# Moving twelve scalings of expert weights from GpSimd to ScalarE, and a bias and its transposition to earlier places

**Profiler page.** The page is one execution under the profiler, slowest core; times in us unless marked ns, Lnnn a source line. Parts: engine busy times, 40 slices in busy tenths (PEclk is TensorE's granted clock), DMA queues, the critical chain, the costliest instruction groups (busy, mean ns, idle before and its releaser), DMA issues.

```text
span 278.7 us, 6485 instructions
## 1 busy us (share of the span) xinstructions
PE 257.4 (92%) x2016; PEld 191.4 (69%) x2016; DVE 213.2 (77%) x668; ACT 173.9 (62%) x376; POOL 180.2 (65%) x367
## 2 busy tenths in 40 slices
PE   7999999998989985998999999999999999899980
PEld 5445444554436773877789798799798798798960
DVE  0359959859969865688998899899897788766671
ACT  2235975765852730675958957967878858656541
POOL 2640004999989899747885775775775864856551
PEclk9999999999999996899999999999999999999996
DMA  7999994996000000000010101001011010111012
GB/s 226 378 397 372 164 221 72 220 151 84 0 1 2 0 4 0 0 5 17 13 31 22 34 24 39 22 20 42 19 26 35 20 40 19 33 32 38 23 36 61
DMA packets 19546, 20.51 MB, mean 74 GB/s; under 512 B 1643, under 2 KB 18870, under 8 KB 18998
## 3 DMA queue, kind: packets, MB, share of 16 engines
q1 hardware_dynamic: 18518, 19.14, 27.9%
q10 hardware_dynamic: 992, 0.93, 1.2%
HBM read 15.78 MB, written 4.19 MB: 72 GB/s over the span
## 4 chain that ended last, share of the span: by engine, by line
PE 37%; POOL 21%; SPq 16%; ACT 12%; issue 6%; DVE 5%; DMA 1%; POOLq 0%; ACTq 0%; DVEq 0%
PE bank L1117 31%; POOL W L471 7%; POOL wtmp L468 5%; POOL W L470 5%; SPq L371 4%; SPq L376 3%; ACT L705 3%; SPq L393 2%; SPq L380 2%; DVE early L1535 2%; ACT early L726 2%; PE bank L1197 2%; ACT L788 2%; SPq L404 1%; PE bank L995 1%
## 5 line engine op out<-in xcount | busy, mean ns | idle before, releaser
L1117 PE MATMUL bank<-W,early 128*128 (+1 forms) x630 | 77.7, 278 | 6.0 <-DVE early L1535 3.7
L1117 PE MATMUL bank<-W,x1T 128*128 (+1 forms) x630 | 75.9, 273 | 0.5 <-ACT early L837 0.5
L1117 PEld LDWEIGHTS bank<-W,early 128*128 128x128 f16 x630 | 61.9, 100 | 15.8 <-issue 4.2
L1117 PEld LDWEIGHTS bank<-W,x1T 128*128 128x128 f16 x630 | 60.9, 98 | 8.6 <-issue 1.1
L920 PE MATMUL bank<-early,wqk 128*128 128x512 f32 x128 | 60.1, 602 | 1.1 <-DMA early<-in_xT 1.1
L1535 DVE SCALAR_TENSOR_TENSOR early<-bank,Csel,early 128x256 f32<-128x256 f32 x95 | 45.7, 481 | 9.2 <-PE bank L1117 2.7
L591 POOL TENSOR_TENSOR early<-early 128x256 f32<-128x256 f32 x29 | 21.0, 725 | 28.4 <-DVE early L1535 27.1
L920 PEld LDWEIGHTS bank<-early,wqk 128*128 128x128 f32 x128 | 22.4, 190 | 21.8 <-issue 21.2
L661 ACT ACTIVATE qk<-bank 128x512 bf16<-128x512 f32 x32 | 19.0, 595 | 29.1 <-PE bank L920 28.9
L788 ACT ACTIVATE early<-early 128x256 f32<-128x256 f32 x32 | 13.3, 417 | 35.5 <-DVE early L1535 35.4
L1289 DVE TENSOR_TENSOR xturn<-qk,turn 128x2048 bf16<-128x2048 bf16 x16 | 20.4, 1276 | 15.7 <-ACT qk L661 15.7
(11 more groups left out here) (139 smaller groups left out, 451.6 us busy)
## 6 DMA issues: line engine op xcount, KB each, us to landing
early<-in_xT SPq DMA_DIRECT2D x16, 256.0 KB, 7.8
xs<-in_x SPq DMA_DIRECT2D x32, 128.0 KB, 6.8
out<-early SPq DMA_DIRECT2D x32, 128.0 KB
W<-in_w1T SPq DMA_DIRECT2D x1, 2048.0 KB, 12.2
W<-in_w2T SPq DMA_DIRECT2D x1, 2048.0 KB, 12.8
W<-in_w1T SPq DMA_DIRECT2D x1, 1024.0 KB, 7.7
W<-in_w2T SPq DMA_DIRECT2D x1, 1024.0 KB, 14.3
wqk<-in_wqkT ACTq DMA_DIRECT2D x1, 512.0 KB, 3.8
```

Of the source, the lines that this page charges most:

```text
L1117: mm = pe.matmul(where[:, 0:DIM], lhs(hx, c), w, start=(k == 0), stop=(k == 5))
```

**Old kernel.**

| | before |
|---|---|
| median of 3 runs | 279.6 us (279.49 to 280.01) |
| profiled execution | 280.48 us, span 278.7 us |
| TensorE matmul busy | 257.4 us (92%) |
| VectorE busy | 213.2 us (77%) |
| ScalarE busy | 173.9 us (62%) |
| GpSimd busy | 180.2 us (65%) |
| mean granted TensorE clock | 0.98 |

**Task.**

```python
# layer 1
q = rope((x @ Wq.T).astype(bf16)); k = rope((x @ Wk.T).astype(bf16))
exp_qk = where(causal, exp(q @ k.T / 16), 0)
o = relu(exp_qk.sum(-1) @ fc1_w.T + fc1_b)
x = layernorm(x + o @ fc2_w.T + fc2_b)
# layer 2: C1, C2, C3 hold a softmax over the top 3 of 12 experts of each row
xa = x @ P_w.T
C1, C2, C3 = (route(xa, U, 3) for U in (U1, U2, U3))
h = gelu(sum over e of C1[:, e] * (x @ W1[e].T))
y = sum over e of C2[:, e] * (h @ W2[e].T) + C3 @ b2
x = layernorm(x + y)
```

**Patch.** GpSimd keeps the scaling of its pieces 0 to 3. For pieces 4 to 15 ScalarE scales the float32 matrix in place (`w_pre`), eight of them among the copies and exponentials of chunks 5 to 7 and four behind the start of tile 0's sums; GpSimd then only rounds and subtracts. The piece is read in place, so GpSimd waits for ScalarE's scaling and for its own piece before. On TensorE the transposition of group 0's C3 moves ahead of the last four dense products of layer 1, and `bias(0, 0)` ahead of tile 1's first-layer products. On ScalarE the copy of C3 moves ahead of tile 0's gelu and the first copy of the bias ahead of `h_high(0)`. On VectorE the last low half of W moves behind `h_low(0)` and tile 1's first-layer sums. For group 6 ScalarE begins the first tile's sums ahead of the copy and the exponentials of the router.

```diff
--- before.py
+++ after.py
@@ -31,7 +31,9 @@
 REC = 4
 
 
+
 NB = 4
+PRE = 4
 WS = NE + 2
 
 
@@ -229,6 +231,7 @@
         scale_done = sem("scale_done")
         whi_done = sem("whi_done")
         w_split = sem("w_split")
+        pre_done = sem("pre_done")
         wlo_done = sem("wlo_done")
         proj_done = sem("proj_done")
         qk_copied = sem("qk_copied")
@@ -465,11 +468,15 @@
                 if n == 0:
                     pool.wait_ge(fc2_spread, 16 * NP)
                     pool.wait_ge(scale_done, 1)
-                link(pool.tensor_scalar(wtmp[:, n % 2, :], Wf[:, WS * m + e + 2, :], scale[:, 1 + m:2 + m], 0.0, ALU.mult,
-                                        ALU.add))
-                link(pool.tensor_copy(W[:, m, e + 1, 0, :], wtmp[:, n % 2, :]))
-                pool.tensor_tensor(W[:, m, e + 1, 1, :], wtmp[:, n % 2, :], W[:, m, e + 1, 0, :], ALU.subtract)\
-                    .then_inc(w_split, 1)
+                scaled = Wf[:, WS * m + e + 2, :]
+                if n < PRE:
+                    raw, scaled = scaled, wtmp[:, n % 2, :]
+                    link(pool.tensor_scalar(scaled, raw, scale[:, 1 + m:2 + m], 0.0, ALU.mult, ALU.add))
+                else:
+                    pool.wait_ge(pre_done, n - PRE + 1)
+                    pool.wait_ge(w_split, n)
+                link(pool.tensor_copy(W[:, m, e + 1, 0, :], scaled))
+                pool.tensor_tensor(W[:, m, e + 1, 1, :], scaled, W[:, m, e + 1, 0, :], ALU.subtract).then_inc(w_split, 1)
 
             def gate_parts(T):
 
@@ -584,6 +591,7 @@
                         piece += 1
             bias_add(0, 0)
             w_piece(piece)
+            assert piece == 2 * (NE - NB) - 1
 
             def late_add(t):
                 pool.wait_ge(acc_begun, taker[slot[t, 1, 0]][1])
@@ -699,6 +707,12 @@
                 act.activation(W[:, m, e + 1, 0, :], Wf[:, WS * m + e, :], ACT.Copy, scale=scale[:, 1 + m:2 + m])\
                     .then_inc(whi_done, 1)
 
+            def w_pre(n):
+                m, e = n // (NE - NB), NB + n % (NE - NB)
+                act.wait_ge(scale_done, 1)
+                raw = Wf[:, WS * m + e + 2, :]
+                act.activation(raw, raw, ACT.Copy, scale=scale[:, 1 + m:2 + m]).then_inc(pre_done, 1)
+
             def exp_route(g):
                 act.wait_ge(dz_done, g + 1)
                 wait(act, C3f_done, g)
@@ -752,11 +766,11 @@
                     normed(3, 0)
                 if (s, pos) == (0, 1) and group(k):
                     bias_copy(k, 0)
-                    if k == 1:
-                        begin(GT)
+                    if k in (1, NG - 2):
+                        begin(GT * k)
                     if routed(k + 1):
                         exp_route(k + 1)
-                    if k > 1:
+                    if k not in (1, NG - 2):
                         begin(GT * k)
                     bias_copy(k, 1)
                 if (s, pos) == (1, 1):
@@ -791,9 +805,15 @@
                 qk_copy(c, 0)
                 if c == 3:
                     w_sum(4)
+                if c == 6:
+                    w_pre(6)
                 qk_copy(c, 1)
                 if c == 0:
                     act.wait_ge(ld_const, 16 * 6)
+                if c == 6:
+                    w_pre(7)
+                if c == 7:
+                    w_pre(9)
                 if c:
                     exps(c - 1, 0)
                 early_aux(c, 0, early)
@@ -804,11 +824,21 @@
                     w_sum(5)
                 if c in (4, 5):
                     w_high(2 * (c - 4))
+                if c == 7:
+                    w_pre(10)
                 qk_copy(c, 2)
+                if c == 5:
+                    w_pre(4)
                 if c:
                     exps(c - 1, 1)
                 if c == 2:
                     w_sum(1)
+                if c == 5:
+                    w_pre(5)
+                if c == 6:
+                    w_pre(8)
+                if c == 7:
+                    w_pre(11)
                 qk_copy(c, 3)
                 if 1 <= c <= 4:
                     gate_relu(c - 1)
@@ -845,15 +875,17 @@
 
             x1_high(1, 1)
             begin(0)
+            for n in range(12, 2 * (NE - NB)):
+                w_pre(n)
             exps(NCH - 1, 0)
             w_high(NB + 2)
             exps(NCH - 1, 1)
             w_high(NB + 3)
+            C3T_copy(0)
             gelu(0)
-            C3T_copy(0)
             begin(1)
+            bias_copy(0, 0)
             h_high(0)
-            bias_copy(0, 0)
             gelu(1)
             normed(2, 0)
             bias_copy(0, 1)
@@ -1188,6 +1220,7 @@
             first(range(6, 8))
             fc(2, 1)
             scores(NCH - 1, 1)
+            C3_transpose(0)
             first(range(8, NE))
 
             def h_transpose(t):
@@ -1204,11 +1237,10 @@
             def routed_first(t, js=range(TOPK)):
                 mixture(t, 0, lambda hx, c: x1T[:, t, hx, c, :], js)
 
-            C3_transpose(0)
+            bias(0, 0)
             routed_first(1)
             pe.wait_ge(exp_done, SPC * NCH)
             h_transpose(0)
-            bias(0, 0)
             route_logits(1)
             pe.wait_ge(wlo_done, NM * NB - 1)
             second(0, range(0, NB - 1))
@@ -1589,9 +1621,9 @@
             fc_add(2, 1)
             first_mixture(0, range(8, NE))
             norm_stats(2)
-            w_low(NB + 3)
             h_low(0)
             first_mixture(1)
+            w_low(NB + 3)
             second_mixture(0, range(0, 3))
             route_max(1)
             second_mixture(0, range(3, 8))
```

**Estimate beforehand.** GpSimd was taken to set the time where the change acts. Gains of 3.66, 2.75 and about 0.5 made 6.9 us, less 1.0, about 6 us: 273.6 us forecast, range 272.0 to 276.0.

**Effect.** New time over old: 0.9772, so faster.

| | before | changed |
|---|---|---|
| median | 279.65 us (279.49 to 280.01, 4 runs) | 273.57 us (273.06 to 273.85, 4 runs) |
| span of the profiled execution | 278.7 us | 272.0 us |
| GpSimd busy, ScalarE busy | 180.2, 173.9 us | 172.6, 181.5 us |

The ratio is 0.9772, 95% interval 0.9745 to 0.9799: 6.1 us or 2.3% faster. A second measurement of the same program gave 0.9780 (0.9763 to 0.9796). The profiled execution of the kernel before took 280.48 us, more than any of its four timed ones, so the two traces lie further apart (6.7 us) than the medians.

A forecast was written before the change was run, and what follows sets the result against it.

The forecast's parts named there:

- The bound: Where the change acts, GpSimd sets the time; VectorE's first second-layer sum waits 5.00 us for GpSimd's bias addition.
- The stop and the slow clock: In the second layer TensorE, its banks full, stands 3.66 us, then runs 2.75 us slower; both were to be gained.
- The slow clock: Behind TensorE's stop, 12 matmuls take 2.72 instead of 1.39 us, the next 24 4.20 instead of 2.78; together 2.75.
- GpSimd's saving: Twelve of sixteen scalings at 0.96 us leave GpSimd, about 11.5 us; the bias addition is ready near 101 us.
- Twelve scalings at 0.72 us: ScalarE gets 8.6 us: four in its 4.63 us wait before the last scores, eight among copies of Q and K.
- The way to the second layer: VectorE's low half of W now runs behind h, gaining about 0.5 of its 0.85 us.
- The 1.0 us taken off for banks: Deducted because twelve second products at 0.7 us each outrun VectorE, so TensorE waits a little for banks.

**Why the prediction was right, and what in its sum was mis-sized.**

**The main cause.** GpSimd's own queue ended the stretch. It held the rounding of expert weights, the first bias addition and the scale and shift of group 2, in that order. TensorE stood for the addition from 104.3 to 108.0 us and then ran at a low clock. With the twelve scalings alone moved to ScalarE, all orders as they were, the kernel took 273.45 us against 280.13; with the orders alone moved it took 280.29. The whole 6.8 us between the two traces arise between group 1's transposition (84.04 and 84.08 us) and group 2's (114.94 before, 108.13 after).

**The bound, right.** The prediction named GpSimd as what sets the time there and the addition as what VectorE waited 5.00 us for. GpSimd's share of the chain that ended last went from 21% to 1%.

**The stop and the slow clock, right as a pair.** The prediction booked 3.66 us for TensorE's stop and 2.75 for the low clock behind it, 6.41 together. From the second layer's first product to group 2's transposition the kernel before needs 13.42 us, and with the scalings alone moved 6.95: 6.47 less.

**The slow clock, right in cause, but not to be had by itself.** When 32 matmuls of zeros filled the stop, the granted clock from 108 to 112 us was 1.00 instead of 0.50, that is 2.4 GHz instead of 1.2. TensorE: Matmul & The Clock Gate, in the Trainium skill (Part 1), has an idle array fall to half of its 2.4 GHz; the 0.50 agrees. But that kernel gained only 0.8 us (0.2 to 1.5), and in its trace group 2's transposition came 1.83 us earlier, not 2.75. TensorE stood 0.81 us for a bank that VectorE had not yet summed. And the normed rows of group 2, which hang on GpSimd's shift, were ready only at 113.04 us, so without that stop TensorE would have waited for them. This second thing of GpSimd's went with the change, as the first did, because the queue is shorter ahead of both: GpSimd's last shift of group 2 begins at 105.29 us instead of 111.69.

**The trace that the sizes came from, not weighed.** The profiled execution of the kernel before took 280.48 us against a median of 279.65, at a mean granted clock of 0.98. Of 25 executions of it in a later measurement, the five with a mean granted clock of 0.98 or less took 280.69 to 281.61 us; the other twenty, at 0.985 to 0.994, had a median of 279.88. So the 2.75 us are probably more than the low clock costs in a typical execution. How much more is open, as no trace of one at the higher mean clock was kept.

**A rival that was not weighed.** From the same reading one could have moved only the addition ahead, at no cost. With it two pieces earlier the kernel took 281.27 us against 280.13: the first stop fell to 0.49 us, but TensorE then stood 4.00 us for group 2's rows, and the clock fell to 0.50 behind that.

**GpSimd's saving, mis-sized by the way it arrives.** About 11.5 us of scalings left, eleven of them ahead of the addition and 10.65 us by their rows, yet the addition starts 5.94 us earlier (100.10 against 106.04). What the rows show of the rest: the first piece began 1.57 us later, behind a DMA. Each of the eight pieces that directly follow another now starts some 0.15 us later behind it, as its rounding waits for that piece's end, 1.2 together. The scale and shift of group 1 took 0.9 more, the splitting of C3 another 1.3. Together 5.0, against a difference of 4.7; the rest of the queue was about 0.3 shorter in sum. The prediction needed only that the addition be ready near 101 us, so this did no harm.

**ScalarE, right.** Twelve scalings at 0.72 us were said to fit into waits; they added 7.6 us to ScalarE's busy time, 0.64 each. Four of them (86.22 to 88.78 us) cut the wait for the last scores from 4.63 to 1.52 us, and TensorE is at 84 us where it was. Leaving all twelve out, and GpSimd's waits for them, made the kernel not faster but 1.7 us slower.

**The way to the second layer, booked too small.** The prediction booked 0.5 us for taking the low half of W out from in front of h. Counted from group 1's transposition, the second layer's first product came at 17.48 us before and at 16.49 in the changed kernel, 0.99 earlier. Of this, 0.40 came with the scalings alone (17.08), which the sum had no term for, and 0.59 with the orders.

**What the orders won there was lost again.** In two traces of the changed kernel TensorE then stood 0.61 and 0.20 us for a bank, and it reached group 2's transposition 24.05 and 23.64 us behind group 1's; with the old orders it was 24.03. By the measured times the orders are worth nothing: 0.9998 (0.9971 to 1.0025) alone, and 0.9746 (0.9705 to 0.9788) for the kernel without them against 0.9772 and 0.9780 with them. The 1.0 us taken off for banks covered more than these stops.

So 273.6 us was forecast and 273.57 measured, but a part of that closeness is luck. Between the two transpositions the traces show a gain of 6.85 us, and its terms are 3.66, 2.75 and 0.99, less 0.61. The forecast had 5.9: its way to the second layer was 0.5 too small and its deduction 0.4 too large. That the measured gain is 6.1 and not 6.85 comes mostly from the trace before, which was 0.8 us longer than the median. The two errors nearly cancelled.

**What to carry to other kernels.**

When one engine's queue holds several things that others will need, look past the first wait: list what else stands behind it in that queue and when it is due, for moving only the first thing ahead turns its wait into the next one. Price a stop and the low clock behind it as one item, and ask what would be the next limit if only the clock were repaired. Compare the profiled execution with the median before its rows become terms of a sum. A mean duration times a count overstates what leaves a queue when the freed operations also carried starts, handshakes and meetings with other engines: look for the time at which the next consumer needs its input, and check only that.

**What was not expected of the hardware.**

Operations of one shape on VectorE and GpSimd took very different times within one trace. In the changed kernel GpSimd's rounding of a 128x512 piece took between 0.61 and 1.64 us and VectorE's low half of one between 0.68 and 1.72, while VectorE's sums with one input in a bank took at most 0.48 each. SBUF — State Buffer, in the Trainium skill (section "Who interferes with whom"), says that a VectorE instruction with two inputs in SBUF contends with a GpSimd instruction that reads SBUF, and that one with at most one input there, outside the 2-port modes, does not. The rows agree in kind: what stretched on VectorE has two inputs in SBUF, what did not reads a bank. VectorE's low half of 1.72 us, for one, began at 92.75 us, when GpSimd began a subtraction that ran from 92.76 to 93.91. No run here took one partner of such a meeting away by itself. So this is not shown to be why the kernel without scalings was 1.7 us slower, and 0.6 us of that was there before any scaling.
